# Recommendation tower: the layer-1 operand of the first 384 samples held as packed pairs in four chunks instead of eight

## The edit

For the 24 units of the first six spreads, `packed` takes the place of `dots`. It has 16 slots for each of the 32 rows of a gram; slot j of row i holds the product with field j or with field j + 16, so that each of the 496 pairs stands once, in four chunks of 128. ScalarE copies the gram's columns 0 to 15, one strip and one quarter of the samples at a time, and VectorE then writes columns 16 to 31 over them where the mask `above` is set. The dense numbers become a product of their own with 16 rows. A layer-1 piece of these batches has five products instead of eight. The spreads from the seventh on and the strips of the last 128 samples keep `dots` and its form; their weight `w1` is loaded later, and beside it the packed weights are loaded.

```diff
+
+
+PACKED = SAMPLES - UNIT * 8
+PACKED_SPREADS = 6
+SLOTS_Q = FIELDS // 2 // STRIPS
 SINGLE = [(UNITS - 2, 0)]
 SINGLE_ROWS = len(SINGLE) * P
...
 
-        dots = sbuf("dots", [P, JO, SAMPLES])
+        dots = sbuf("dots", [P, JO, SAMPLES - PACKED])
+
+        packed = sbuf("packed", [P, SLOTS_Q, PACKED])
+        dense = sbuf("dense", [DENSE, PACKED])
+        above = sbuf("above", [P, SLOTS_Q], int32)
+        w1_packed = sbuf("w1_packed", [P, SLOTS_Q, HIDDEN1])
+        w1_dense = sbuf("w1_dense", [DENSE, HIDDEN1])
...
-            return slice(UNIT * first, UNIT * (first + n))
+            at = UNIT * first - (0 if STYLE[b] == "dense" else PACKED)
+            return slice(at, at + UNIT * n)
+
+        def packed_slots(k, t, q, half):
+
+            at = UNIT * SPREADS[k][0] + 4 * SLOTS * t
+            cols = FIELDS // 2 * half + SLOTS_Q * q
+            src = gram_ps[k % 2][FIELDS * t:FIELDS * (t + 1), :, cols:cols + SLOTS_Q]
+            dst = packed[FIELDS * q:FIELDS * (q + 1), :, at:at + 4 * SLOTS]
+            return dst, src.rearrange("i g j -> i j g")
 
         def spread(copy, k, t, q, *args):
...
             src = gram_ps[k % 2][FIELDS * t:FIELDS * (t + 1), 0:n_slots, JO * q + skip:JO * (q + 1)]
-            at = UNIT * first + n_slots * t
+            at = UNIT * first - PACKED + n_slots * t
             dst = dots[FIELDS * q:FIELDS * (q + 1), skip:JO, at:at + n_slots]
             return copy(dst, src.rearrange("i g j -> i j g"), *args)
...
             sp.wait_ge(emb_here[0][1], 16)
-            sp.dma_start(dots[0:FIELDS, 0, :], dense_t).then_inc(dense_here, 16)
+            sp.dma_start(dots[0:FIELDS, 0, :], dense_t[:, PACKED:]).then_inc(dense_here, 16)
+            sp.dma_start(dense[:, :], dense_t[0:DENSE, 0:PACKED]).then_inc(dense_here, 16)
             load_table(1)
             sp.wait_ge(single_ready, 1)
...
                     load_table(n // 2 + RAW)
-                if n < JO // 2:
-                    for j in (2 * n, 2 * n + 1):
-                        sp.dma_start(w1[:, j, :], w1_in[:, j, :]).then_inc(w1_here, 16)
-                if n == JO // 2:
+                if n < SLOTS_Q:
+                    sp.dma_start(w1_packed[:, n, :], w1_packed_in[:, n, :]).then_inc(packed_here, 16)
+                elif n >= AT_ONCE:
+                    sp.dma_start(w1[:, n - AT_ONCE, :], w1_in[:, n - AT_ONCE, :]).then_inc(w1_here, 16)
+                if n == SLOTS_Q:
+                    sp.dma_start(w1_dense[:, :], w1_dense_in).then_inc(packed_here, 16)
                     sp.dma_start(w2[:, :, :], w2_in).then_inc(w2_here, 16)
                 sp.reg_load(held, single_rows[0:1, i:i + AT_ONCE])
...
         @block.scalar
         def _(act):
-            for s, dst, src in ((w3_here, w3, w3_in), (b1_here, b1, b1_in), (b2_here, b2, b2_in)):
+            for s, dst, src in ((above_here, above, above_in), (w3_here, w3, w3_in), (b1_here, b1, b1_in), (b2_here, b2, b2_in)):
...
+                if k < PACKED_SPREADS:
+                    for t in (2 * half, 2 * half + 1):
+                        for q in range(STRIPS):
+                            last = act.activation(*packed_slots(k, t, q, 0), ACT.Copy)
+                        last.then_inc(bases_done, 1)
+                    return
                 for q in range(STRIPS):
                     last = spread(act.activation, k, half, q, ACT.Copy)
...
-                for q in range(STRIPS):
-                    last = spread(dve.tensor_copy, k, 2 + half, q)
+                if k < PACKED_SPREADS:
+                    for t in (2 * half, 2 * half + 1):
+                        dve.wait_ge(bases_done, STRIPS * k + t + 1)
+                        for q in range(STRIPS):
+                            dst, src = packed_slots(k, t, q, 1)
+                            mask = above[FIELDS * q:FIELDS * (q + 1), :].unsqueeze(2)
+                            last = dve.copy_predicated(dst, mask.to_broadcast([FIELDS, SLOTS_Q, 4 * SLOTS]), src)
+                else:
+                    for q in range(STRIPS):
+                        last = spread(dve.tensor_copy, k, 2 + half, q)
                 if half == 1:
                     last.then_inc(dots_dve, 1)
...
             dve.wait_ge(slot_row_here, 16)
+            dve.wait_ge(above_here, 16)
             one_hots(0)
...
                     pe.wait_ge(dots_dve, k - 1)
-                    pe.wait_ge(dots_act, k - 1)
+                    if k - 2 >= PACKED_SPREADS:
+                        pe.wait_ge(dots_act, k - 1 - PACKED_SPREADS)
                 for s in range(SLOTS):
                     slot = SLOTS * (u - SPREADS[k][0]) + s
                     for c in range(CHUNKS):
...
-                pe.wait_ge(dots_act, k)
+                if k > PACKED_SPREADS:
+                    pe.wait_ge(dots_act, k - PACKED_SPREADS)
                 if HOME[b] == 1:
                     pe.wait_ge(pick_act, CHUNKS * len(PICKED))
...
-                for j in range(JO):
-                    last = pe.matmul(h1_ps(b, m), w1[:, j, P * m:P * (m + 1)], dots[:, j, columns(b)],
-                                     start=(j == 0), stop=(j == JO - 1))
-                last.then_inc(h1_done, 1)
+                for j in range(SLOTS_Q):
+                    pe.matmul(h1_ps(b, m), w1_packed[:, j, P * m:P * (m + 1)], packed[:, j, columns(b)],
+                              start=(j == 0), stop=False)
+                pe.matmul(h1_ps(b, m), w1_dense[:, P * m:P * (m + 1)], dense[:, columns(b)],
+                          start=False, stop=True).then_inc(h1_done, 1)
 
             def layer1_strips(b):
...
                 if u == 10:
-                    pe.wait_ge(dense_here, 16)
-                    pe.wait_ge(w1_here, 16 * JO)
+                    pe.wait_ge(dense_here, 32)
+                    pe.wait_ge(packed_here, 16 * (SLOTS_Q + 1))
                     pe.wait_ge(w2_here, 16)
                     pe.wait_ge(w3_here, 16)
...
                 if u == 29:
+                    pe.wait_ge(w1_here, 16 * JO)
                     layer1_strips(3)
...
 
+    slot, row = np.mgrid[0:FIELDS // 2, 0:FIELDS]
+    above = (row > slot) & (row < slot + FIELDS // 2)
+    other = np.where(above, slot + FIELDS // 2, slot)
+    weights = np.zeros((FIELDS, FIELDS, HIDDEN1), a["W_top1"].dtype)
+    weights[first, second] = weights[second, first] = a["W_top1"][:len(first)]
+    w1_packed = weights[row, other].reshape(STRIPS, SLOTS_Q, FIELDS, HIDDEN1).transpose(0, 2, 1, 3)
+    above = above.reshape(STRIPS, SLOTS_Q, FIELDS).transpose(0, 2, 1).reshape(P, SLOTS_Q)
+
```

More of the change, by code:

```diff
@@ L70, in spreads_until, with build_program @@
     return sum(1 for first, n in SPREADS if first + n <= u)
-def build_program(nc, tables, ids, single_ids, picked_ids, slot_rows, picked_tables, dense_t, w1_in, b1_in, w2_in, b2_in, w3_in, y_out):
+def build_program(nc, tables, ids, single_ids, picked_ids, slot_rows, picked_tables, w1_packed_in,
+                  w1_dense_in, above_in, dense_t, w1_in, b1_in, w2_in, b2_in, w3_in, y_out):
     from contextlib import ExitStack
@@ L133, in build_program @@
         w1_here = sem("w1_here")
+        packed_here = sem("packed_here")
+        above_here = sem("above_here")
+        bases_done = sem("bases_done")
         w2_here = sem("w2_here")
@@ L717 @@
         "w1": w1.reshape(P, JO, HIDDEN1),
+        "w1_packed": w1_packed.reshape(P, SLOTS_Q, HIDDEN1),
+        "w1_dense": a["W_top1"][len(first):],
+        "above": above.astype(ids_in.dtype),
         "b1": a["b_top1"].reshape(M1, P).T,
@@ L731 @@
     build_program(nc, t["tables"], t["ids"], t["single_ids"], t["picked_ids"], t["slot_rows"], picked_tables,
+                  t["w1_packed"], t["w1_dense"], t["above"],
                   t["dense_t"], t["w1"], t["b1"], t["w2"], t["b2"], t["w3"], y)
```

## What the kernel has to compute

```python
e = jnp.stack([tbl_0[ids[:, 0]], tbl_1[ids[:, 1]], ...
               tbl_31[ids[:, 31]]], axis=1)           # 512 x 32 x 256
iu, ju = jnp.triu_indices(32, k=1)
z = jnp.einsum('bnd,bmd->bnm', e, e)[:, iu, ju]       # 512 x 496
h = jnp.concatenate([z, dense_ctx], axis=1)           # 512 x 512
h = jnp.maximum(h @ W_top1 + b_top1, 0.0)             # 512 x 512
h = jnp.maximum(h @ W_top2 + b_top2, 0.0)             # 512 x 256
y = h @ W_top3                                        # 512 x 1
```

## Where the time went without the edit

| | |
|---|---|
| median of 3 runs | 169.11 us (168.47 to 169.9) |
| profiled execution, its own time and its span | 170.24 us, 168.4 us |
| TensorE matmuls, busy | 138.7 us (82%) |
| VectorE, busy | 89.2 us (53%) |
| ScalarE, busy | 74.2 us (44%) |
| GpSimd, busy | 108.3 us (64%) |
| chain that ended last | PE 53%, POOL 25%, issue 9%, DMA 6%, DVE 3%, ACT 2% |

### One profiled run, no edit

One profiled execution on the slowest core, in us unless ns is written; L12 is line 12 of the kernel. 1 busy time (PEld: TensorE's weight loads), 2 busy tenths in 40 slices (PEclk: granted clock), 3 DMA queues, 4 the chain that ended last, 5 costly groups with the idle time before them and its releaser, 6 DMA issues.

```text
span 168.4 us, 7065 instructions
## 1 busy us (share of the span) xinstructions
PE 138.7 (82%) x2944; PEld 123.2 (73%) x2944; DVE 89.2 (53%) x245; ACT 74.2 (44%) x180; POOL 108.3 (64%) x116
## 2 busy tenths in 40 slices
PE   0042989829988892999999997999977999997995
PEld 0032978729978791999999986999866899476874
DVE  2098567718987594734974028218247138053531
ACT  0062347218662581532853336228335236176441
POOL 3777777777777777777777777777777777200000
PEclk9999999996999999599999999999999999999998
DMA  3956998897969678683433433433433333200000
GB/s 41 279 190 223 372 379 254 289 376 203 350 236 257 240 193 307 144 346 101 121 95 99 123 101 103 122 99 103 120 97 106 117 100 109 82 6 4 4 0 0
DMA packets 9987, 27.34 MB, mean 162 GB/s; under 512 B 2914, under 2 KB 4195, under 8 KB 8932
## 3 DMA queue, kind: packets, MB, share of 16 engines
q0 software_dynamic: 5328, 14.56, 28.2%
q1 hardware_dynamic: 4196, 12.33, 22.0%
q10 hardware_dynamic: 432, 0.00, 0.1%
HBM read 26.88 MB, written 0.00 MB: 160 GB/s over the span
## 4 chain that ended last, share of the span: by engine, by line
PE 53%; POOL 25%; issue 9%; DMA 6%; DVE 3%; ACT 2%; ACTq 0%
POOL emb L276 25%; PE mlp_ps L569 14%; PE gram_ps L530 9%; PE embT_ps L513 8%; PE mlp_ps L544 8%; DMA emb<-in_tables,rows 5%; PE mlp_ps L616 5%; PE embT_ps L616 2%; PE embT_ps L589 2%; DVE dots L210 2%; PE mlp_ps L581 2%; DMA ids_sb<-in_ids 1%; PE embT_ps L603 1%; ACT dots L210 1%; PE mlp_ps L628 1%
## 5 line engine op out<-in xcount | busy, mean ns | idle before, releaser
L276 POOL DMA_INDIRECT emb<-in_tables,rows x111 | 107.8, 971 | 35.4 <-issue 32.3
L513 PE MATMUL embT_ps<-ident,emb 128*128 128x128 f32 x222 | 32.6, 283 | 19.6 <-DMA emb<-in_tables,rows 19.6
L217 DVE COPY embT<-embT_ps 128x512 f32<-128x512 f32 (+1 forms) x32 | 20.0, 624 | 52.3 <-PE embT_ps L513 52.1
L513 PEld LDWEIGHTS embT_ps<-ident,emb 128*128 128x128 f32 x222 | 26.0, 146 | 21.9 <-issue 11.2
L544 PE MATMUL mlp_ps<-onehot,high 128*128 128x256 f32 x128 | 36.8, 319 | 3.9 <-DVE low L437 3.8
L544 PE MATMUL mlp_ps<-onehot,low 128*128 128x256 f32 x128 | 34.7, 303 | 0.0
L544 PEld LDWEIGHTS mlp_ps<-onehot,high 128*128 128x128 f32 x128 | 27.3, 213 | 5.2 <-DVE low L437 4.3
L530 PE MATMUL gram_ps<-embT 128*32 128x32 f32 x2048 | 27.4, 201 | 1.0 <-issue 0.9
L530 PEld LDWEIGHTS gram_ps<-embT 128*32 128x32 f32 x2048 | 23.0, 111 | 7.2 <-issue 6.3
L544 PEld LDWEIGHTS mlp_ps<-onehot,low 128*128 128x128 f32 x128 | 27.4, 214 | 0.0
L217 ACT ACTIVATE embT<-embT_ps 128x512 f32<-128x512 f32 (+1 forms) x32 | 17.5, 546 | 19.5 <-PE embT_ps L513 19.3
(11 more groups left out here) (39 smaller groups left out, 48.5 us busy)
## 6 DMA issues: line engine op xcount, KB each, us to landing
raw<-in_tables SPq DMA_DIRECT2D x8, 1024.0 KB, 8.0
w<-in_w SPq DMA_DIRECT2D x8, 256.0 KB
emb_single<-in_tables SPq DMA_DIRECT2D x128, 1.0 KB
emb<-in_tables,rows POOLq DMA_INDIRECT x111, 4.0
picked_sb<-in_picked_ids SPq DMA_DIRECT2D x8, 128.0 KB, 5.5
w<-in_w SPq DMA_DIRECT2D x1, 512.0 KB
ids_sb<-in_ids SPq DMA_DIRECT2D x1, 68.0 KB, 2.0
dots<-in_dense_t SPq DMA_DIRECT2D x1, 64.0 KB, 2.6
```

The lines of the kernel that those rows point to most:

```text
L217: return copy(dst, src, *args)
L276: pool.indirect_dma_start(emb[:, u % RING, g, :], None, tables, bass.IndirectOffsetOnAxis(rows[:, g, u:u + 1], 0),).then_inc(emb_here[u % ...
L513: last = pe.transpose(embT_ps[u % 2][c][:, g, :], src[:, P * c:P * (c + 1)], ident[:, :])
```

## Forecast, written ahead of the run

Gathers, issued every 1.26 us, were taken to bound the end: of 9 us saved on TensorE at most 0.9 us counts, and batch 2 recovers the longer spread. Gain 0 to 0.9 us: 168.6 us, range 167.6 to 170.4 us.

## Timing with the edit

New time over old: 1.0569, so slower.

The changed kernel took 181.79 us (median of 4, 177.91 to 184.7) against 169.5 us before (median of 4, 168.47 to 170.7): 1.0569 times as long, 95% interval 1.0389 to 1.0749 (taken over the quicker executions of both; the medians stand as 1.07 to 1). A second measurement gave 181.25 us (177.0 to 183.0) against 170.38 us. The executions of the changed kernel spread over 7 us, and with them TensorE's mean granted clock, from 0.891 at 184.7 us to 0.941 at 177.91 us; so the profile shown here is that of an execution of 177.0 us (span 175.2 us, from the second measurement), and the one of 184.7 us (span 182.9 us) stands beside it where they differ.

A forecast was written before the change was run, and what follows sets the result against it.

The forecast's parts named there:

- 2.5 us later: Start of batch 2 on TensorE: the longer spread delays it 2.5 us from 128.48 us, less time batches 0 and 1 saved.
- again about when its rows land: TensorE at unit 29: batch 2's four shorter pieces give back 3 us, so it arrives about when the gathered rows land.
- Dots are ready some 4.9 us after the gram instead of 2.4 us: Spread on ScalarE and VectorE: sixteen copies each, at 0.21 and an estimated 0.25 us, make dots ready 4.9 us after the gram.
- The stated way to a slower kernel: VectorE's spread: predicated copies at 0.5 us hold dots and eviction 4 us longer; near 171 us; slower by over 1% 0.12.
- starts between 128.5 and 131 us: Batch 2's start on TensorE, 128.48 us before: the longer spread, less savings of batches 0 and 1, puts it there.
- Each of the twelve pieces loses some 0.75 us: 9 us: Layer-1 pieces of the first three batches: five products instead of eight, about 1.25 us instead of 2.0, saving 9 us of TensorE work.
- The end can move forward by about 0.9 us at most: Kernel end: unit 29's last gather lands near 140.3 us, its transposes start at 140.84 us, so at most 0.9 us is gained.

## Looking back

### Why the prediction was wrong

**The step that failed, and the main cause.** The spread copies the grams into the operand of layer 1; until it is done TensorE waits for its dots. The prediction carried the longer spread as lateness alone, "2.5 us later", to be won back by the shorter pieces, so that TensorE would meet unit 29 "again about when its rows land". It put the wait's effect on TensorE's clock at nothing. The runs showed that the main loss is there. Dots were ready about 4.8 us after the gram instead of 2.4 us, TensorE stood idle for 2.7 to 3.8 us at the start of batches 1 and 2 where it had stood up to 1.1 us, and its granted clock fell from 1.00 (2.4 GHz) to 0.50 (1.2 GHz). The pieces that were to catch up then ran at half speed: 2.80 us a piece instead of 1.50, six transposes 1.47 us instead of 0.81.

When 14 extra products filled each of the two waits, with the spread as long as before, the clock stayed at 1.00 there and the time was 173.49 us against 170.83 us for the kernel before beside it; the changed kernel took 181.25 us against 170.38 us. So by the medians about 8 of the 10.9 us go with the clock, and about 5 of 7.9 us in the executions that kept a mean clock above 0.90. With eight spread instructions on each engine again instead of sixteen, and the predicated copies left out, the clock held through batch 1 and the time was that of the kernel before (171.17 against 170.83 us, ratio 1.0021, 0.9969 to 1.0073). When the kernel before made its copies twice, the clock fell at the same two places, with no packed piece in it; its 179.22 us are only in part the clock.

**"Dots are ready some 4.9 us after the gram instead of 2.4 us": right.** The predicated copy of 32x64 took 0.224 us (0.25 estimated), the plain one 0.215 us, and the dots of batch 1 were ready 4.8 us after the gram. The stated way to a slower kernel, a predicated copy of 0.5 us, did not happen; it was slower with the copy below its estimated price.

**Batch 2 "starts between 128.5 and 131 us": wrong.** It started at 135.29 us in an execution of 177.0 us, and at 132.57 us even with the clock held, 4.1 us late. The prediction delayed batch 2 by one spread and let batches 0 and 1 pay for it. But batch 1 itself started 2.4 us late, and with the clock held the last gram of batch 2 was still 1.7 us late (its spread began at 127.73 instead of 126.04 us); the second spread's own 2.4 us came on top. Of the 1.7 us, 0.9 us is a wait that the prediction did not have: in ScalarE's program the clip of batch 1's last piece stands behind the sixteen copies, and layer 2 waited for it.

**"Each of the twelve pieces loses some 0.75 us: 9 us": the term was mis-sized.** At full clock a piece went from 1.98 to 1.50 us, because the product with 16 rows takes 0.41 us in the chain where one with 128 rows takes 0.22, and the six transposes behind it went from 0.66 to 0.81 us: 0.33 us a unit, some 4 us in all. With the dense product padded to 128 rows a piece took 1.31 us and the transposes 0.66 us, 0.67 us less than before, near the forecast, and the kernel took 175.21 instead of 181.25 us. The four pieces of batch 2 thus give back 1.2 us with the clock held (4.1 us late at its start, 2.9 us at unit 29), not 3 us.

**"The end can move forward by about 0.9 us at most", as the gathers set unit 29: not contradicted.** GpSimd's last gather still started at 143.2 us with 2.8 us to landing, and the kernel with eight spread instructions on each engine, whose TensorE waited 0.5 us for dots and 3.9 us for gathers from 98 to 140 us, gained nothing measurable. As its clock fell behind two of these gather waits, it is no clean test of the limit.

**Where the time went.** In the execution of 177.0 us unit 29 started 6.6 us late (147.48 against 140.84 us), and the span ended 6.8 us later. With the clock held it started 2.9 us late: 2.4 us from batch 1's later dots, up to 4.1 us at batch 2, less 1.2 us given back; the other 3.8 us, by difference, are half clock behind the waits. The execution of 184.7 us has waits for dots of much the same length (3.8 and 3.2 us) and 13.7 us at half clock at each; there unit 29 started at 153.55 us.

**What stays open.** How long the clock stays down. Behind waits for dots of 2.5 to 3.8 us it was 3.4 us with the old pieces and with packed pieces whose dense product has 128 rows, and 3.4, 6.8 or 13.7 us with the 16-row product. Half of eight executions with the 16-row product had a mean clock below 0.90, none of four without it; that speaks for the shape, but four executions are few. Against it stands a stretch of 6.8 us in the kernel before with its copies made twice, from 36 to 43 us, ahead of all layer-1 products. No run separates the shape from chance.

### What to carry to other kernels

A wait added to TensorE is not priced by its length alone: look at the granted clock behind it, and put products, best real ones, into it. Starting the dependent work one unit later may serve as well; no run here tried it. Packing that takes away products but doubles the instructions of the spread moves the work to the engine whose latency stands in front of TensorE, and half the size is not half the price: a copy of 32x64 took 0.222 us where one of 32x128 took 0.292. Count what queues behind those instructions as well. Keep the products of a piece in one shape: one product with 16 rows among those with 128 cost 0.34 us a piece, about half of what dropping three products saved.

### What the runs showed of the hardware

TensorE's clock fell from 1.00 to 0.50 in waits for dots of 2.5 to 3.8 us, or up to 1.2 us behind them, and the waits of 1.1 us in the kernel before left it at 1.00. The length alone does not tell: in the changed kernel's execution of 177.0 us it fell at a wait of 1.5 us, and with the dense product in 128 rows a wait of 1.8 us at the same place left it at 1.00. The Trainium skill ("TensorE: Matmul & The Clock Gate", "Part 1: The HAM clock gate") calls the throttled state the default that activity releases. The trace agrees in part: the clock was at 1.00 through the 42 us from 102 to 144 us once products filled the waits, but in the execution of 184.7 us it stayed at 0.50 for 12 us with TensorE busy 12.00 us of them (107 to 119 us).

Beside loads of 128 rows a weight load of 16 rows did not overlap the load ahead of it: it began 1.09 us after the first of eight loads of 128 rows, where a ninth of 128 rows began after 0.88 us.
